# Unread matmuls moved to two steps of an edge loop, and narrow ones added to the other six

## The diff under test

Four unread matmuls of 512 columns run in step 4 and two in step 6, behind the waits for VectorE's rows instead of ahead of them; step 1 has them no more. The other six steps get one unread matmul of 256 columns ahead of those waits. Each of the 25 tiles of the opening stage gets one of 256 columns, and the opening has seven wide ones instead of four. In the unrolled steps s < 3, two wide ones stand on either side of `layer2`.

```diff
-HOLD = 4
+HOLD = {4: 4, 6: 2}
...
                 pe.wait_ge(consts, 3)
-                idle_matmuls(pe, ps_e[:, :], ident[:, :], 4)
+                idle_matmuls(pe, ps_e[:, :], ident[:, :], 7)
                 pe.wait_ge(wn_scaled, 2)
                 for u in range(NT):
                     here = slice(u * P, u * P + P)
                     if u % FT == 0:
                         pe.wait_ge(xt_in[u // FT], 32)
+                    idle_matmuls(pe, ps_e[:, 0:2 * P], ident[:, :], 1, 2)
                     since(pe, f_ready, u - 6)
...
                             since(pe, acc_done, u - 1)
-                            if r == 1:
-                                idle_matmuls(pe, ps_g[ur % 2][:, :], ident[:, :], HOLD)
+                            if r not in HOLD:
+                                idle_matmuls(pe, ps_g[ur % 2][:, 0:2 * P], ident[:, :], 1, 2)
                             pe.wait_ge(sel_ready, u + 1)
                             pe.wait_ge(prod_done, u + 1)
+                            if r in HOLD:
+                                idle_matmuls(pe, ps_g[ur % 2][:, :], ident[:, :], HOLD[r])
                             window_sums(pe, ur % 2, agg_done)
+                        if isinstance(s, int) and s < 3:
+                            idle_matmuls(pe, ps_g[0][:, :], ident[:, :], 2)
                         if runs(s, NGRP):
                             layer2(s, r % 2)
+                        if isinstance(s, int) and s < 3:
+                            idle_matmuls(pe, ps_g[0][:, :], ident[:, :], 2)
```

## The program it belongs to

```python
h = gelu(edge_scalar_attr @ Wfc1 / sqrt(8))
h = gelu(h @ Wfc2 / sqrt(64))
w = h @ Wfc3 / sqrt(64)
gs, gv = f_s[edge_src], f_v[edge_src]
# mid0..mid3: products of w, gs, gv and edge_attr
out = segment_sum(mid, edge_dst)
...
x = layernorm(x + first_layer(x, ...))
x = layernorm(x + second_layer(x, ...))
```

## Where the time went without the edit

| what | value |
|---|---|
| time, median of three | 3315.89 us |
| the profiled execution's own time, and its span | 3294.83 us, 3293.0 us |
| busy share of TensorE, VectorE, ScalarE, GpSimd | 91%, 57%, 27%, 62% |
| granted TensorE clock, mean of the span | 0.804 |
| granted clock, 630 to 830 us (first layer) | 0.63 |
| TensorE busy, 630 to 830 us | 169.57 of 200 us |
| GpSimd busy, 630 to 830 us | 92.95 of 200 us |
| granted clock, 2200 to 3293 us (second layer) | 0.99 |

### Profiler output for the unedited kernel

One profiled execution on the slowest core, in us unless ns is written; L12 is line 12 of the kernel. 1 busy time (PEld: TensorE's weight loads), 2 busy tenths in 40 slices (PEclk: granted clock), 3 DMA queues, 4 the chain that ended last, 5 costly groups with the idle time before them and its releaser, 6 DMA issues.

```text
span 3293.0 us, 78275 instructions
## 1 busy us (share of the span) xinstructions
PE 2986.9 (91%) x22942; PEld 2409.7 (73%) x22942; DVE 1887.8 (57%) x4934; ACT 884.6 (27%) x2125; POOL 2029.9 (62%) x1636
## 2 busy tenths in 40 slices
PE   7888988888888997799798999999999999999997
PEld 4566656666666665566567888888989898988983
DVE  4465555554555545554555666666666666666664
ACT  1111111111111111111113444444444444444442
POOL 4455444444444444444524888888888888888884
PEclk6567575656666566756769999999999999999999
DMA  5322222222222222222227888888888888888887
GB/s 155 91 67 78 72 70 70 81 68 66 71 77 70 70 65 75 80 71 64 77 66 147 139 140 140 140 140 141 142 142 143 142 143 142 143 142 142 142 140 166
DMA packets 393427, 355.60 MB, mean 108 GB/s; under 512 B 67472, under 2 KB 344208, under 8 KB 393136
## 3 DMA queue, kind: packets, MB, share of 16 engines
q0 software_dynamic: 150528, 141.40, 29.5%
q1 hardware_dynamic: 234880, 194.92, 22.5%
q10 hardware_dynamic: 7984, 18.86, 1.7%
HBM read 244.73 MB, written 135.90 MB: 116 GB/s over the span
## 4 chain that ended last, share of the span: by engine, by line
PE 81%; another core or an unknown queue 8%; issue 2%; DVE 2%; SPq 1%; ACT 1%; DMA 1%; DVEq 0%; POOL 0%; ACTq 0%; POOLq 0%
PE ps_o L1142 10%; PE ps_w L1124 10%; PE ps_g L963 8%; PE ps_d L1153 8%; PE ps_o L1140 7%; PE ps_g L966 6%; PE ps_w L990 6%; PE ps_h L978 6%; PE ps_x L1166 5%; PE ps_g L109 4%; PE ps_h L983 4%; PE ps_x L1099 3%; PE ps_p L1011 1%; SPq L724 1%
## 5 line engine op out<-in xcount | busy, mean ns | idle before, releaser
L775 POOL DMA_INDIRECT tab<-summed,sidx x784 | 1225.2, 1563 | 289.4 <-issue 223.1
L755 POOL DMA_INDIRECT gat<-f,gidx x768 | 751.1, 978 | 845.3 <-DVE tb L1250 614.6
L1465 DVE TENSOR_TENSOR gat<-ps_w,xg 128x768 f32<-128x768 f32 x392 | 375.4, 958 | 265.9 <-PE ps_w L1124 250.3
L1142 PE MATMUL ps_o<-ro_v,gat 128*128 128x96 f32 x3136 | 479.3, 275 | 0.0
L1142 PEld LDWEIGHTS ps_o<-ro_v,gat 128*128 128x128 f32 x3136 | 414.2, 192 | 0.0
L978 PE MATMUL ps_h<-ea,w 16*128 16x256 f32 x392 | 202.2, 609 | 232.3 <-ACT h L819 182.2
L916 ACT ACTIVATE xg<-ps_x 128x768 f32<-128x768 f32 x392 | 296.4, 808 | 336.5 <-PE ps_x L1166 335.6
L1124 PE MATMUL ps_w<-hid,wf 64*128 64x128 f32 x4704 | 369.9, 290 | 2.0 <-ACT hid L917 2.0
L1227 DVE TENSOR_TENSOR ohot<-pos,rel_f 128x96 f32<-128x96 f32 x196 | 50.8, 259 | 550.6 <-PE ps_g L966 326.3
L963 PEld LDWEIGHTS ps_g<-sel,ta 128*128 128x128 f32 x1568 | 274.8, 262 | 101.9 <-issue 92.4
L1124 PEld LDWEIGHTS ps_w<-hid,wf 64*128 64x128 f32 x4704 | 294.6, 188 | 70.3 <-issue 45.0
(11 more groups left out here) (224 smaller groups left out, 3743.9 us busy)
## 6 DMA issues: line engine op xcount, KB each, us to landing
pre<-in_src_rows SPq DMA_DIRECT2D x196, 256.0 KB
pre<-feat SPq DMA_DIRECT2D x784, 36.0 KB
pre<-in_ea SPq DMA_DIRECT2D x196, 128.0 KB
feat<-fst ACTq DMA_DIRECT2D x25, 576.0 KB
gat<-f,gidx POOLq DMA_INDIRECT x784
hot_dst<-in_dst_rows SPq DMA_DIRECT2D x98, 128.0 KB
hot_dir<-sh_rows SPq DMA_DIRECT2D x98, 128.0 KB
dst_bc<-hot_dst SPq DMA_DIRECT2D x196, 64.0 KB
```

The costliest lines, as they stand in the source:

```text
L755: pool.indirect_dma_start(out=gat[:, r % 4, k, :], out_offset=None, in_=t["f0"], in_offset=bass.IndirectOffsetOnAxis(ap=gidx[:, r // 4, at ...
L775: pool.indirect_dma_start(out=t["tabs"][into[k]], out_offset=bass.IndirectOffsetOnAxis(ap=sidx[:, r, k:k + 1], axis=0), in_=summed[:, r, k ...
L1142: last = pe.matmul(ps_o[:, k, 96 + 64 * c:192 + 64 * c], prod[:, ur % 2, k, 1 + c, :], ro_v[:, c, :], start=True, stop=True)
L1465: dve.tensor_tensor(prod[:, r % 2, :, :, :].rearrange("p k c e -> p k (c e)"), ps_w4[:, :, 0:3 * P], xg[:, r // 2, r % 2 * 2:r % 2 * 2 + 2 ...
```

## Timing with the edit

The kernel now needs 1.4% more time.

The changed kernel took 3347.34 us, the median of ten runs (3318.64 to 3363.43), against 3296.63 us for the kernel before in the same session (ten runs). The ratio is 1.0135, with a 95% interval of 1.009 to 1.0179: it is slower, clear of the noise, by less than 2%. (The ratios in this text are those on record, with their intervals, and differ a little from the quotients of the medians, here 1.0154.)

The account below looks back on a forecast made before the run. TensorE was taken to carry the 66.7 us turn: 17 us gained less 7 leaves 10, taken as 8, over some 22 turns 176 us; opening matmuls cost some 10 us. Forecast 3150 us, range 3040 to 3320.

Parts of the forecast that it names:

- 8 us a turn of the loop: First-stage loop: 17 us gained less 7 leaves 10 us a turn, taken as 8; over some 22 turns 176 us.
- Steps 7, 0 and 1 run at the high clock, 3 x 3.4 = 10 us: Loop, behind the wait ahead of step 7: these three steps no longer run slow, saving 10 us a turn.
- the second wait: Loop, TensorE's wait ahead of step 7, 5.64 us in the turn shown: longer steps 4 and 6 fill most, 4 us.
- The move was counted as free: Loop: moving four wide matmuls from step 1 to step 4 changes the length by about nothing.
- the way to the other side: Loop: second wait stays, narrow matmuls raise no clock, steps 2 and 3 slow too; about 3450 us; slower given 0.14.
- the two terms for length: Loop: two wide matmuls added in step 6, at most 2.9 us; six half as wide, at most 4.3 us.
- steps 5 and 6 gained: Loop: steps 5 and 6 run at the high clock in about half of the turns, saving 3 us.
- The cost of 10 us forecast for it: Opening: the unread matmuls with the first-stage tiles cost some 10 us.
- 2 us of its 10 back: Loop: 8 us a turn taken in place of 10, since waits may grow when TensorE is faster.

## Looking back

### Why the prediction was wrong

The forecast was 3150 us, faster, by 8 us a turn of the loop; the time is 3347 us, and a turn is 2.1 us longer. **The main cause: the narrow unread matmuls (one of 256 columns in each of six steps) raise no clock and lengthen every slow step.** With them taken out of the loop, and the wide ones (512 columns) left where the change put them, the kernel took 3229 us, 1.6% less than before; with them the same kernel took 3347 us. In the profiles they add 5.8 us to a turn (68.4 against 62.6 us), the move of the wide ones saves 3.7 us (66.3 to 62.6 us), and the two together are the loss. With the narrow ones kept and the wide ones back in their old step the kernel took 3348 us, a ratio to before of 1.0201: where narrow ones stand in the loop, the move gains nothing.

- **"Steps 7, 0 and 1 run at the high clock, 3 x 3.4 = 10 us": this is the step that failed.** It needed the clock to stay up from step 4 through the second wait, the one ahead of step 7. The longer steps 4 and 6 were to let the gathers finish under them and fill that wait. It did get shorter, from 4.6 to 3.3 us where it comes, but it came in 20 of 21 turns instead of nine, since steps 5 and 6 were now fast in every turn. Behind it the clock was low, at once or by the start of step 0. In the turn shown TensorE then worked for 43.9 us without a gap, with a narrow matmul in each of the five steps, and the clock stayed low to the next wide ones. Steps 7, 0 and 1 took 7.56, 11.30 and 8.15 us, against 7.29, 10.48 and 10.31 before: steps 7 and 0 gained nothing, and step 1 is shorter only because its wide matmuls are gone.
- **The move was counted as free, and it was not.** The forecast took only the length of the wide matmuls. In step 1 they had also given steps 2 and 3 the high clock, 3.90 and 3.96 us; now these take 8.15 us each, 8.4 us a turn that the sum did not have (6.7 us of it by the move, the rest by the narrow ones in them).
- **What the sum left out on the other side:** the wait of 6.89 us (mean) ahead of step 4 is gone where steps 1 to 3 are slow, and stayed (6.0 us, mean) with the wide ones back in step 1 and steps 2 and 3 fast. It pays for most of the loss in steps 2 and 3. This is why the loss is 1.35% and not the 3450 us that the prediction gave as the way to the other side. The mechanism of that way, a second wait that stays and narrow matmuls without effect, is the one that came. No sum is given for its price, and the vanished wait is not named in it.
- **Of the two terms for length, one held.** The two wide ones in step 6 take 1.98 us (forecast at most 2.9). The six narrow ones were forecast at most 4.3 us a turn. One takes 1.22 us at the low clock and 0.70 at the high one; a step grows by 0.85 us (7.30 to 8.15) and 0.43 us (3.89 to 4.32), 4.7 us for five slow steps and a fast one, and the turn grew by 5.8 us.
- **Right: steps 5 and 6 gained.** They are fast in every turn now instead of in nine of 21 (where the clock had come up in step 4 without any unread matmul): 5.86 to 4.32 us and 7.38 to 6.70 us, 2.2 us a turn net of the unread matmuls in them; 3 us were forecast with those matmuls counted apart.
- **The opening is not the cause.** The loop of before with the opening as changed took 3299 us, a ratio of 1.0014 (0.9981 to 1.0048), although the granted clock of its first 100 us rose from 0.62 to 0.86. The cost of 10 us forecast for it lies inside this interval, and is neither shown nor excluded.
- **Why the second wait could not be filled.** With half of the gathers left out, and every unread matmul kept, the waits vanished, the granted clock was 1.00 (2.4 GHz) from 210 to 1100 us, steps 7, 0, 1, 2 and 3 took 4.3 to 6.1 us, and the kernel took 2743 us. The gathers take 1.25 us each from start to start, four to a group, 5.0 us. Five of the eight steps take 3.9 to 4.3 us when fast. When such steps follow one another, the gathers run on without a pause, and TensorE soon waits, in most cases until they run out. Four more wide matmuls in step 7 show the same from the other side: step 0 fell from 11.3 to 6.4 us, a new wait opened up to three steps later, and the kernel took 3270 us. The gain was capped by the gathers, then, and the unread matmuls did not get round them; whether by their issuing or by their transfers is open. The forecast took 2 us of its 10 back because waits may grow when TensorE is faster: that was the right fear, at too small a price.

On the clock, the Trainium skill's page "TensorE: Matmul & The Clock Gate" (section "What's actually happening") says that the low clock is the default and that activity releases it. By that rule alone the long stretch without a gap should have come up; the trace does not bear this out there, with 43.9 us of recorded work at 1.2 GHz, and agrees for the wide ones, inside whose 5.15 and 6.67 us the clock rose. The section "HAM oscillation — how this bites in real kernels" of the Trainium skill's page "TensorE: Matmul & The Clock Gate" describes a loop whose every turn starts at the low clock, because of the wait ahead of it. The trace agrees in the turn shown, with 4.02 us of waiting and 1.19 in place of 0.69 us for the next matmul; in six of the 20 turns with this wait the first matmul behind it was still fast, and the clock fell within that step or at the start of the next.

### What to carry to other kernels

Look in the trace for the clock to rise inside unread matmuls: here it rose inside the wide ones, while the narrow ones, inside which it did not, were dead weight, and taking them out alone was worth 3% of this kernel. Before moving one that works, read which later steps live off the clock that it raised, and price those too. Where a mean wait changes, count in how many turns it comes before calling it longer. Where a faster engine only meets the next wait, look for what the wait lies over: here it was a run of gathers, and unread matmuls did not remove it.

### What was not expected of the hardware

- Work without a recorded gap need not raise the clock. TensorE showed no gap for 43.9 us, in steps of 8.15 us and one of 11.34, and stayed at 1.2 GHz (0.50 granted from 687 to 731 us); in the four unread matmuls of 512 columns that ran next the clock rose, within 5.15 to 6.67 us in the rows shown. Nor is it that such work never raises it: in the kernel before, step 4 held no unread matmul, and the clock came up by its end in nine of 21 turns and not in eleven. What decides between them stays open.
- Signals of TensorE come late while gathers run on. At one wait of the kernel before, the records of three semaphores that TensorE raises at the end of its matmuls show them 8.40, 7.92 and 7.15 us after the recorded ends, all within 0.14 us of each other; VectorE and ScalarE both went on right then, and the profile names no instruction that released them. In the stretch from 400 to 900 us of the kernels before and after, all 18 waits of TensorE over 1.5 us lie over a run of 8 or 11 gathers without a pause, and 14 end 2.0 to 2.6 us after the last one. With half of the gathers there was no such wait. Whether the issuing or the transfers do it, and by what path, stays open.
